# Two convolutions and a block code on eight cores: held outputs moved among the half-precision steps, earlier loads of x, later memsets of pads, ScalarE's chunk operations in quarters

## The chip, the cores and the metric

The kernel runs on all 8 cores of one Trainium2 chip. A time is device microseconds of the slowest core. A core has five engines that run their own instruction streams and wait for each other by semaphores: TensorE (PE; its weight loads are PEld), VectorE (DVE), ScalarE (ACT), GpSimd (POOL) and SyncE (SP), which here only issues DMAs.

## The reference

```python
out = relu(conv3x3(x, w1) + b1)                  # 16 images, 16 channels, 512 x 512
y = conv3x3(out, w2) + b2 + x                    # layer 0
left = pad(y[..., :W - 1], 1 on the left); xc = y - left          # layer 1
lsb = power of two from max |xc|;  q = round(xc / lsb) * lsb
# image 0 only (d = ...[0]): in each 8 x 8 block, channels 0 and 1 and a constant are the base;
# r = the other channels' least squares fit on the base, quantised; where the squared error is
# at most 10 and the block isn't flat, r replaces q
return rr + left                                  # rr of image 0 is added to every image
```

The step `lsb` needs the largest difference over the whole tensor. The kernel guesses it from a part, goes on with the guess, and checks at the end, by half-precision convolutions with an error bound over everything, that the guess holds; where it doesn't, a second program in the same launch does all of it exactly. With these inputs that second program is skipped.

## The kernel before, in words

Each core owns 64 of the 512 rows. The images are taken two by two (a pair is two images of one half of the 16; 8 pairs), and two pairs are a group. Work is cut into numbered steps, and each engine has a loop over the step number `t` in which it issues its share of several steps; what an engine does in an iteration is thus a fixed order, and only semaphores make it wait.

- Steps 0 to 19, *exact*: the ten tiles of seven rows of pairs 0 and 1. x is split into a high and a low half of fp32 precision (`high` on ScalarE makes `xh`, `low` on GpSimd makes `xl` from x and `xh`), `conv` on TensorE does 18 matmuls (lines 949, 951, 953) for the first convolution of step t and 18 for the second one of step t − 4. Between them stand the ReLU, its low half (`low` on VectorE, line 1266) and a *seam copy* by DMA (`copy_seam`, line 545) of the rows that neighbouring tiles share. `y_of` on VectorE adds x, `diff_of` (line 1256) forms the differences, `max_of` their largest. The outputs of these 20 steps can't be finished yet, since `rr` isn't known: `hold` stores them in `y_scratch`. They are the *held outputs*. Differences of pair 0 go to `d_scratch` (`store_diff`, lines 569 and 570). The guess is stored by line 676.
- Steps 20 to 475, *half precision*: per group 57 tiles of eight rows of both pairs, for the check. GpSimd loads x as f16 into a ring of `XG` slots (`load_quad`, line 728; a *quad* is one such tile of a group, for two steps). TensorE does `sweep` (lines 979 to 997), ScalarE the ReLU (`bounded_relu`, 865 or 861) and then `y` (`bounded_y`, 871, in four slots), GpSimd its differences (`bounded_diff`, 735, in four slots), and VectorE takes the largest of x (`check_x`, 1273) and of the differences (`check_diff`, 1281), once per two steps. TensorE works at most two steps ahead of ScalarE in each of two PSUM halves, ScalarE's `y` waits until GpSimd is done with the `y` of four before, and GpSimd waits for VectorE's check of the two before.
- Among these steps the code of image 0 is computed in four *chunks* of 128 columns, 72 steps apart (`chunk_at`, the first starts at step 52). A chunk has twelve stages, six steps apart: in stage 2 ScalarE rounds (lines 932 and 935), stage 3 GpSimd and VectorE form products and sums, 4 to 8 the fit, in stage 9 ScalarE squares the error (917) and VectorE sums it and chooses (`chunk_work`, lines 1118 to 1235), in stage 10 ScalarE scales (928), in stage 11 SyncE stores to `rr_scratch`. The chunks lie in the space of `xt`, x's ring of the exact steps.
- Steps 476 to 535, *exact* again: the ten tiles of the other six pairs, now with `rr` at hand: `load_result` (lines 555 and 556), the addition `result` on GpSimd (716), `store` (560).
- The held outputs: `load_final` (622 to 624) brings one back with its part of `rr`, VectorE adds (1456), `store_final` (629) stores it. `final_at` gives the step of each; the load is issued by SyncE at that step, VectorE adds two steps later, the store is issued four steps later. Their space, `fr` and `fy`, is that of `h16`, the ReLU output of the half-precision steps, so `load_final` waits until those are over.

SyncE issues in program order and stands at the first wait that isn't met. So does each other engine. `load_x` (lines 536 to 539) is issued two steps ahead of its step.

The lines that set the places:

```python
XG_AHEAD = 5                                    # line 72
self.quad_at = {q.at - 2 - XG_AHEAD: q for q in self.quads}          # line 148
self.final_at = {final + apart * v: v for v in range(HELD)}          # line 153
if t and t + XAHEAD < N and steps[t + XAHEAD].exact:                 # line 672
    load_x(steps[t + XAHEAD])
```

## Time and profile before

| | us |
|---|---|
| median of three runs | 2020.1 (2017.54 to 2021.32) |
| the profiled execution | 2014.88 |
| its span, the slowest core (core 2) | 2013.1 |
| spans of the other cores | 1988.6 to 2007.6 |
| TensorE busy | 1890.5 (94%) |
| VectorE busy | 1562.2 (78%) |
| GpSimd busy | 1447.5 (72%) |
| ScalarE busy | 1352.4 (67%) |

The page shows one execution on core 2. The busy shares are means over three stretches with different limits: exact steps until about 200 us, half-precision steps until about 1428 us, exact steps to the end. They are told apart by the view that gives busy time by stretch, by the waits of a stretch (who waited for whom; "SPq" is SyncE's queue), and by the timeline (instructions of an engine in order of time, with the idle time before each and what ended it). The granted clock is TensorE's, 1.00 being 2.4 GHz and 0.50 being 1.2 GHz.

### The profile page before, as it was taken

To read this page: it belongs to the slowest core of one execution; us is meant where nothing else is said; L and a number is where in the kernel's file an instruction comes from. 1 tells how busy PE (TensorE), PEld (TensorE's weight loads), DVE (VectorE), ACT (ScalarE), POOL (GpSimd) and SP (SyncE) were. 2 spreads that over 40 slices of the span, in tenths; PEclk is the share of its full clock that TensorE was granted. 3 is DMA by queue.
4 is the path that set the end of the run, shared out by engine and by line. 5 is a ranking of instruction groups with operands and counts; after the bars stand their busy time and mean duration, and the time that the engine had idled before them with its cause. 6 is when DMAs were issued, how large, how long until landed. Compare 5 with 4: busy or idle time off the path is not lost.

```text
span 2013.1 us, 63483 instructions; the slowest of 8 cores (1988.6 to 2013.1 us)
## 1 busy us (share of the span) xinstructions
PE 1890.5 (94%) x28140; PEld 1088.7 (54%) x28140; DVE 1562.2 (78%) x989; ACT 1352.4 (67%) x1316; POOL 1447.5 (72%) x900
## 2 busy tenths in 40 slices
PE   7997999999999999999999999999999999987995
PEld 5875544444444444444444444444587777766884
DVE  3654799989798989888899888888487686756566
ACT  4543488887788788878887888888754454454451
POOL 4222388898799899989998888888665565554663
PEclk8999999999999999999999999999999899999998
DMA  4569576668666966776678777677168777776563
GB/s 113 141 152 159 100 121 108 97 98 136 92 101 97 139 98 102 105 126 100 91 117 139 107 106 104 103 105 107 42 183 240 215 212 211 223 213 178 158 171 109
DMA packets 194055, 267.77 MB, mean 133 GB/s; under 512 B 27474, under 2 KB 152946, under 8 KB 193778
## 3 DMA queue, kind: packets, MB, share of 16 engines
q0 software_dynamic: 120384, 119.55, 40.9%
q1 hardware_dynamic: 73112, 144.10, 26.6%
q8 instruction: 225, 3.69, 0.7%
q14 instruction: 52, 0.43, 0.1%
q10 hardware_dynamic: 282, 0.00, 0.0%
HBM read 316.23 MB, written 57.17 MB: 185 GB/s over the span
## 4 chain that ended last, share of the span: by engine, by line
PE 32%; POOL 26%; issue 20%; DVE 15%; DMA 3%; ACT 1%; SPq 1%; POOLq 0%; ACTq 0%; DVEq 0%
PE P L979 11%; POOL early_a L735 10%; PE P L988 7%; POOL ot_a L716 6%; DVE most_d_a L1281 6%; POOL xl_a L706 6%; DVE most_x_a L1273 5%; PE P L949 4%; PE P L951 4%; PE P L953 4%; POOL x_a L728 3%; PE P L997 2%; DMA d_scratch<-diff_a 2%; DMA xt_a<-in_x 1%; DVE st_a L1109 1%
## 5 line engine op out<-in xcount | busy, mean ns | idle before, releaser
L735 POOL TENSOR_TENSOR early_a<-y_a 128x1024 f16<-128x1024 f16 x448 | 848.6, 1903 | 189.4 <-ACT y_a L871 149.2
L979 PE MATMUL P<-h_a,w_a 64*64 64x512 f16 x5376 | 670.3, 381 | 24.8 <-ACT y_a L871 14.7
L979 PE MATMUL P<-x_a,w_a 64*64 64x512 f16 x5472 | 682.6, 381 | 4.6 <-issue 4.6
L1281 DVE TENSOR_REDUCE most_d_a<-early_a 128x1 f32<-128x2048 f16 x224 | 511.4, 2283 | 131.2 <-POOL early_a L735 130.6
L865 ACT ACTIVATE h_a<-P,bias 128x1024 f16<-128x1024 f32 x400 | 445.1, 1113 | 198.8 <-PE P L988 195.6
L1273 DVE TENSOR_REDUCE most_x_a<-x_a 128x1 f32<-128x2048 f16 x228 | 518.7, 2277 | 0.1
L871 ACT ACTIVATE y_a<-P,bias2w_a 128x1024 f16<-128x1024 f32 x448 | 498.8, 1113 | 16.1 <-POOL early_a L735 16.0
L979 PEld LDWEIGHTS P<-h_a,w_a 64*64 64x64 f16 x5376 | 267.5, 106 | 391.4 <-issue 212.4
L988 PE MATMUL P<-h_a,w_a 64*32 64x512 f16 x5376 | 446.2, 381 | 0.5 <-issue 0.5
L706 POOL TENSOR_TENSOR xl_a<-xt_a,xh_a 128x1024 fp32r<-128x1024 f32 x80 | 195.0, 2437 | 332.5 <-ACT xh_a L822 315.0
L997 PE MATMUL P<-x_a,w_a 64*32 64x512 f16 x3584 | 423.9, 382 | 1.5 <-issue 1.5
L988 PE MATMUL P<-x_a,w_a 64*32 64x512 f16 x5424 | 376.2, 377 | 3.5 <-PE P L979 1.8
L988 PEld LDWEIGHTS P<-h_a,w_a 64*32 64x32 f16 x5376 | 155.9, 90 | 240.2 <-issue 186.0
L1266 DVE SCALAR_TENSOR_TENSOR h_a<-P,h_a 128x1024 fp32r<-128x1024 f32 x80 | 97.8, 1222 | 231.9 <-ACT h_a L850 231.8
L979 PEld LDWEIGHTS P<-x_a,w_a 64*64 64x64 f16 x5472 | 264.4, 106 | 15.9 <-issue 10.7
L949 PE MATMUL P<-xh_a,w1h 128*128 128x512 f32 x480 | 199.4, 415 | 48.2 <-POOL xl_a L706 40.3
L1256 DVE TENSOR_TENSOR diff_a<-yt_a 128x1024 f32<-128x1024 f32 x80 | 169.6, 2120 | 60.6 <-DMA d_scratch<-diff_a 60.6
L850 ACT ACTIVATE h_a<-P 128x1024 fp32r<-128x1024 f32 x80 | 82.0, 1025 | 194.9 <-PE P L953 194.7
L949 PE MATMUL P<-h_a,w2h 128*128 128x512 f32 x480 | 191.7, 399 | 17.4 <-DMA h_a<-h_a 15.6
L951 PE MATMUL P<-xl_a,w1h 128*128 128x512 f32 x480 | 196.8, 410 | 0.0
L953 PE MATMUL P<-xh_a,w1l 128*128 128x512 f32 x480 | 196.4, 409 | 0.0
L951 PE MATMUL P<-h_a,w2h 128*128 128x512 f32 x480 | 191.3, 399 | 0.0
(123 smaller groups left out, 2136.1 us busy)
## 6 DMA issues: line engine op xcount, KB each, us to landing
x_a<-in_x POOLq DMA_DIRECT2D x228, 512.0 KB, 5.6
xt_a<-in_x SPq DMA_DIRECT2D x80, 384.0 KB, 4.8
out<-ot_a SPq DMA_DIRECT2D x60, 512.0 KB, 4.1
rt_a<-rr_scratch SPq DMA_DIRECT2D x60, 192.0 KB, 3.4
xt_a<-in_x SPq DMA_DIRECT2D x160, 64.0 KB, 4.7
y_scratch<-yt_a SPq DMA_DIRECT2D x20, 512.0 KB, 4.8
h_a<-y_scratch SPq DMA_DIRECT2D x20, 512.0 KB, 3.5
out<-h_a SPq DMA_DIRECT2D x20, 512.0 KB, 5.4
```

Of the source, the lines that this page charges most:

```text
L706: nc.gpsimd.tensor_tensor(out=data(xl, u.e % 2), in0=xt[:, u.e % XR, :, :], in1=data(xh, u.e % 2).bitcast(F32), op=ALU.subtract).then_inc( ...
L735: nc.gpsimd.tensor_tensor(out=d16[:, u.m % DC, :, :], in0=y[:, :, 1:W + 1], in1=y[:, :, 0:W], op=ALU.subtract).then_inc(bd_done, 1)
L865: nc.scalar.activation(to, z, ACT.Relu, bias=p.bias1[:, 2:3]).then_inc(bh_done, 1)
L871: nc.scalar.activation(y16[:, u.m % YC, :, 1:W + 1], bank(P2, u.s), ACT.Identity, bias=bias2w[:, 0:1]).then_inc(by_done, 1)
L949: nc.tensor.matmul(out, wh[:, k, :], high[:, slot, at:at + W], start=False, stop=False, skip_group_check=True)
L951: nc.tensor.matmul(out, wh[:, k, :], low[:, slot, at:at + W], start=False, stop=False, skip_group_check=True)
L953: last = nc.tensor.matmul(out, wl[:, k, :], high[:, slot, at:at + W], start=False, stop=(k == 2), skip_group_check=True)
L979: mm = nc.tensor.matmul(P[to, :], w[rows, k, :], src[rows, k:k + W], start=k == 0, stop=False, skip_group_check=True)
L988: mm = nc.tensor.matmul(P[to, :], w[rows, k, :], src[rows, k:k + W], start=False, stop=k == 2, skip_group_check=True)
L997: mm = nc.tensor.matmul(P[to, :], w[rows, :], src[rows, 1:1 + W], start=False, stop=True, skip_group_check=True)
L1273: nc.vector.tensor_reduce(most_x[:, quad.n:quad.n + 1], quad_x(quad), op=ALU.max, axis=AX.XY, apply_absolute_value=True).then_inc(bx_check ...
L1281: nc.vector.tensor_reduce(most_d[:, g:g + 1], d, op=ALU.max, axis=AX.XYZ, apply_absolute_value=True).then_inc(bd_checked, 1)
```

## The change

Held outputs: `MAIN` gets another `final`, 338 in place of 481, and `apart` 7 in place of 2, so they are loaded, added and stored between steps 338 and 475. Their space is now `rt` and `ot`, which the exact steps with results use, and those wait for the held outputs' end. `load_final` no longer waits for the half-precision convolutions.

x: the f16 ring gets eight slots and loads are issued one step sooner; the first seven are issued at steps 4, 6, ... 16. The first three exact x loads after the half-precision steps (`again`) are issued six steps sooner.

Pads: the memsets of the pads of `h16`, `x16` and `y16` move into iteration 1 of GpSimd's loop; VectorE's first wait no longer includes them, TensorE's first half-precision step now does.

ScalarE's chunk operations: each of lines 917, 928, 932 and 935 becomes four operations on a quarter of the columns, in four steps in a row; those who wait for one now count four.

```diff
-XG, HC, YC, DC = 7, 6, 4, 4
-XG_AHEAD = 5
+XG, HC, YC, DC = 8, 6, 4, 4
+XG_AHEAD = 6
+EARLY_QUAD = 4
...
-        self.quad_at = {q.at - 2 - XG_AHEAD: q for q in self.quads}
+        self.quad_at = {EARLY_QUAD + 2 * q.n if q.n < XG - 1 else q.at - 2 - XG_AHEAD: q for q in self.quads}
+        again = [u.s for u in self.exact if u.s > 2 and not self.steps[u.s - 3].exact and self.steps[u.s - 3].s > 0]
+        self.x_at = {}
+        for u in self.exact:
+            self.x_at.setdefault(u.s - XAHEAD - (EARLY_X if u.s in again else 0), []).append(u)
...
-FINALS = HELD + 2 * SWEEPS * GROUPS + LAG + 1
+FINALS = HELD + LAG + 6 + BASE_LEAD + 3 * 72 + 66 + 4
...
-            base=HELD + LAG + 6, final=FINALS, stretch=6, spacing=72, apart=2)
+            base=HELD + LAG + 6, final=FINALS, stretch=6, spacing=72, apart=7)
...
+    fr = rt if flag is None else sb("fr", [128, 2, W])
+    fy = ot if flag is None else sb("fy", [128, 2, 2, W])
...
+    def pieces(t, ago):
+        size = 8 // PARTS
+        for part in range(PARTS):
+            k = plan.chunk_at.get(t - ago * plan.stretch - (part if plan.stretch > 1 else 0))
+            if k is not None:
+                yield k, slice(size * part, size * part + size), part
...
+            if flag is None and HELD <= u.o < HELD + RR:
+                sp.wait_ge(f_done, HELD)
...
-            sp.wait_ge(c_raw, k + 1)
+            sp.wait_ge(c_raw, PARTS * (k + 1))
...
-                    sp.wait_ge(by_conv, 2 * len(plan.bounded))
...
+            if flag is None and HELD <= u.o < HELD + OR:
+                pool.wait_ge(f_stored[i], HELD // 2 * 16)
...
-                if chunk_at(t, 9) is not None:
-                    k = chunk_at(t, 9)
+                for k, r, part in pieces(t, 9):
                     act.wait_ge(c_err, k + 1)
-                    nc.scalar.activation(cp[:, 1, :, :], cp[:, 1, :, :], ACT.Square).then_inc(c_err2, 1)
+                    nc.scalar.activation(cp[:, 1, r, :], cp[:, 1, r, :], ACT.Square).then_inc(c_err2, 1)
...
                 if u.k == 0:
                     pe.wait_ge(w16_ready, 1)
+                    pe.wait_ge(edges, 4)
...
             if chunk_at(t, 9) is not None:
                 k = chunk_at(t, 9)
-                dve.wait_ge(c_err2, k + 1)
+                dve.wait_ge(c_err2, PARTS * (k + 1))
```

How the order of instructions changes is shown at three places. The first is ScalarE at stage 9 of a chunk: `h_a` is the ReLU of a half-precision step, `y_a` its `y`, and `xt_a` the chunk. Before:

```order
L871 ACTIVATE y_a<-P,bias2w_a 128x2x512 [waits bd_done_a,by_conv_a]
L917 ACTIVATE xt_a<-xt_a 128x1024 [waits c_err_a]
L865 ACTIVATE h_a<-P,bias 128x2x512 [waits by_conv_a,bz_conv_a]
L871 ACTIVATE y_a<-P,bias2w_a 128x2x512 [waits bd_done_a,by_conv_a]
L865 ACTIVATE h_a<-P,bias 128x2x512 [waits by_conv_a,bz_conv_a]
```

and now:

```order
L888 ACTIVATE y_a<-P,bias2w_a 128x2x512 [waits bd_done_a,by_conv_a]
L933 ACTIVATE xt_a<-xt_a 128x256 [waits c_err_a]
L882 ACTIVATE h_a<-P,bias 128x2x512 [waits by_conv_a,bz_conv_a]
L888 ACTIVATE y_a<-P,bias2w_a 128x2x512 [waits bd_done_a,by_conv_a]
L933 ACTIVATE xt_a<-xt_a 128x256 [waits c_err_a]
L882 ACTIVATE h_a<-P,bias 128x2x512 [waits by_conv_a,bz_conv_a]
L888 ACTIVATE y_a<-P,bias2w_a 128x2x512 [waits bd_done_a,by_conv_a]
L933 ACTIVATE xt_a<-xt_a 128x256 [waits c_err_a]
L882 ACTIVATE h_a<-P,bias 128x2x512 [waits by_conv_a,bz_conv_a]
L888 ACTIVATE y_a<-P,bias2w_a 128x2x512 [waits bd_done_a,by_conv_a]
L933 ACTIVATE xt_a<-xt_a 128x256 [waits c_err_a]
```

The last quarter stands three ReLUs and three `y` behind the place of the whole operation. VectorE's sum of the squares, which waits for all four (`c_err2`), keeps its place in VectorE's order.

The second is VectorE at a held output's addition. Before, among the exact steps (`h_a` here is the space of `h16`, `f_in` tells of the loads):

```order
L1266 SCALAR_TENSOR_TENSOR h_a<-P,h_a 128x2x512 [waits h_high_a]
L1246 TENSOR_TENSOR yt_a<-P,xt_a 128x2x512 [waits added_a,conv2_done_a]
L1261 TENSOR_REDUCE maxes_a<-diff_a 128x1 [waits y_diff_a]
L1456 TENSOR_TENSOR h_a<-h_a 128x1024 [waits f_in1_a]
L1256 TENSOR_TENSOR diff_a<-yt_a 128x1024 [waits y_done_a]
```

and now, among the half-precision steps:

```order
L1296 TENSOR_REDUCE most_d_a<-early_a 128x1 [waits bd_done_a]
L1288 TENSOR_REDUCE most_x_a<-x_a 128x1 [waits bx_in7_a]
L1471 TENSOR_TENSOR ot_a<-ot_a,rt_a 128x1024 [waits f_in0_a]
L1296 TENSOR_REDUCE most_d_a<-early_a 128x1 [waits bd_done_a]
L1288 TENSOR_REDUCE most_x_a<-x_a 128x1 [waits bx_in0_a]
```

The addition stood behind an exact step's largest difference and now stands between a check of x and a check of differences.

The third is GpSimd at the end of the first exact stage (`xl_a` is x's low half, `x_a` the f16 ring, `early_a` a half-precision difference). Before:

```order
L706 TENSOR_TENSOR xl_a<-xt_a,xh_a 128x2x512 [waits x_high_a] x2
L728 DMA x_a<-in_x 128x4x512
L706 TENSOR_TENSOR xl_a<-xt_a,xh_a 128x2x512 [waits x_high_a]
L728 DMA x_a<-in_x 128x4x512 x4
L735 TENSOR_TENSOR early_a<-y_a 128x1024 [waits by_done_a]
```

and now:

```order
L745 DMA x_a<-in_x 128x4x512
L721 TENSOR_TENSOR xl_a<-xt_a,xh_a 128x2x512 [waits x_high_a] x2
L745 DMA x_a<-in_x 128x4x512
L752 TENSOR_TENSOR early_a<-y_a 128x1024 [waits by_done_a] x2
L745 DMA x_a<-in_x 128x4x512 [waits bx_checked_a,by_conv_a]
```

The four loads in a row behind the last `xl` are one; the others stand earlier, between the `xl` of steps 5 to 17.

## Rows read from the trace of the kernel before

**Rows 1.** Spans and granted clock of the cores

```profile
core 0: 2007.3 us, clock 0.981
...
core 2: 2013.1 us, clock 0.976
```

**Rows 2.** Busy us by stretch: PE, PEld, DVE, ACT, POOL, clock, DMA

```profile
1100.00:1420.00 320.00, 319.46 (x6916) 142.94 (x6912) 277.17 (x125) 267.46 (x263) 275.55 (x184) 1.00 0.68 102
```

**Rows 3.** The same view, two stretches of the second exact stage

```profile
1508.00:1845.00 337.00, 313.36 (x1292) 249.37 (x1292) 235.62 (x168) 161.84 (x154) 192.69 (x72) 0.96 0.75 218
1866.00:1966.00 100.00, 100.00 (x428) 80.42 (x428) 63.73 (x61) 48.81 (x46) 63.93 (x23) 0.99 0.61 166
```

**Rows 4.** Who TensorE waited for, 1508 to 1845: us, times, longest

```profile
PE P L949 <- POOL xl_a L706: 23.0, 10, 3.6
```

**Rows 5.** Who SyncE's queue waited for, the same stretch

```profile
SPq L622 <- DMA out<-h_a: 92.1, 18, 6.4
```

**Rows 6.** Who TensorE waited for, 240 to 1100 us

```profile
PE P L979 <- ACT y_a L871: 14.7, 13, 2.2
...
PE P L979 <- DMA x_a<-in_x: 5.6, 3, 2.8
```

**Rows 7.** TensorE in order of time: start, us, operation, idle before

```profile
199.90 0.77 PE L949 MATMUL P<-h_a,w2h 128*128 128x512 f32 x1 [11.32 <-DMA h_a<-h_a]
```

**Rows 8.** Line 949 alone, core 2: us, PE (count), PEld (count), clock, DMA

```profile
1508.00:1845.00 337.00, 175.07 (x431) 83.40 (x431) 0.96 0.75 218
1866.00:1966.00 100.00, 56.36 (x142) 26.86 (x143) 0.99 0.61 166
```

**Rows 9.** Line 949 alone, core 0

```profile
1508.00:1845.00 337.00, 178.35 (x443) 84.44 (x443) 0.98 0.76 224
```

**Rows 10.** VectorE in order of time around 1484 us

```profile
1484.09 2.41 DVE L1456 TENSOR_TENSOR h_a<-h_a 128x1024 f32<-128x1024 f32 x1
```

**Rows 11.** GpSimd in order of time around 1484 us

```profile
1483.01 2.41 POOL L706 TENSOR_TENSOR xl_a<-xt_a,xh_a 128x1024 fp32r<-128x1024 f32 x1 [4.92 <-ACT xh_a L822]
1485.38 3.40 POOL L716 TENSOR_TENSOR ot_a<-yt_a,rt_a 128x1024 f32<-128x1024 f32 x1
```

**Rows 12.** GpSimd in order of time, fourth chunk

```profile
1039.79 1.89 POOL L735 TENSOR_TENSOR early_a<-y_a 128x1024 f16<-128x1024 f16 x1 [0.60 <-DVE most_d_a L1281]
```

**Rows 13.** ScalarE in order of time, fourth chunk

```profile
1030.79 1.05 ACT L917 ACTIVATE xt_a<-xt_a 128x1024 f32<-128x1024 f32 x1
...
1037.58 1.11 ACT L871 ACTIVATE y_a<-P,bias2w_a 128x1024 f16<-128x1024 f32 x1
...
1041.69 1.45 ACT L861 ACTIVATE h_a<-P,bias1m_a,clear_a 128x512 f16<-128x512 f32 x2 [0.44 <-PE P L988]
1043.03 1.12 ACT L871 ACTIVATE y_a<-P,bias2w_a 128x1024 f16<-128x1024 f32 x1
1044.25 1.44 ACT L861 ACTIVATE h_a<-P,bias1m_a,clear_a 128x512 f16<-128x512 f32 x2
```

**Rows 14.** DMA issues, 1040 to 1075 us: count, KB each, median us to landing

```profile
x_a<-in_x POOLq DMA_DIRECT2D x8, 512.0 KB, 8.1
```

**Rows 15.** GpSimd in order of time, end of the first exact stage

```profile
171.02 3.01 POOL L728 DMA_DIRECT2D x_a<-in_x  x4
```

**Rows 16.** VectorE in order of time, end of the first exact stage

```profile
185.31 1.22 DVE L1256 TENSOR_TENSOR diff_a<-yt_a 128x1024 f32<-128x1024 f32 x1 [9.31 <-DMA d_scratch<-diff_a]
...
214.05 1.22 DVE L1256 TENSOR_TENSOR diff_a<-yt_a 128x1024 f32<-128x1024 f32 x1 [20.73 <-DMA d_scratch<-diff_a]
```

**Rows 17.** DMA issues, 160 to 195 us

```profile
guess_scratch<-guess_a SPq DMA_DIRECT2D x1, 0.4 KB, 21.2
```

**Rows 18.** ScalarE in order of time, half-size operations of the base

```profile
254.47 0.63 ACT L924 ACTIVATE ab_a<-db_a 128x512 bf16<-128x512 f32 x1
```

**Rows 19.** VectorE in order of time, fourth chunk

```profile
1033.78 1.21 DVE L1118 TENSOR_REDUCE st_a<-xt_a 128x16 f32<-128x1024 f32 x1
...
1037.38 2.27 DVE L1281 TENSOR_REDUCE most_d_a<-early_a 128x1 f32<-128x2048 f16 x1
```

More of the change, by code:

```diff
@@ L69 @@
 XAHEAD = 2
+EARLY_X = 6
 XL = 3
-XG, HC, YC, DC = 7, 6, 4, 4
-XG_AHEAD = 5
+XG, HC, YC, DC = 8, 6, 4, 4
+XG_AHEAD = 6
+EARLY_QUAD = 4
 LOADS = 1
@@ L86 @@
 CHUNKS = NW
+PARTS = 4
 BASE_LEAD = 22
@@ L327, in run_stage @@
     pb = sb("pb", [128, 3, 8, GW])
-    if flag is not None:
-        fr = sb("fr", [128, 2, W])
-        fy = sb("fy", [128, 2, 2, W])
+    fr = rt if flag is None else sb("fr", [128, 2, W])
+    fy = ot if flag is None else sb("fy", [128, 2, 2, W])
     spark = sb("spark", [128, 1])
@@ L393, in run_stage @@
         h16 = sb("h16", [128, HC, TW], F16)
-        idle = h16[:, :, :].rearrange("p s w -> p (s w)").bitcast(F32)
-        fr = idle[:, 0:2 * W].rearrange("p (s w) -> p s w", s=2)
-        fy = idle[:, 2 * W:6 * W].rearrange("p (s i w) -> p s i w", s=2, i=2)
         zero = h16[:, 0, 16:16 + W]
@@ L671, in _ @@
                     store_diff(steps[u])
-                if t and t + XAHEAD < N and steps[t + XAHEAD].exact:
-                    load_x(steps[t + XAHEAD])
+                if t:
+                    for u in plan.x_at.get(t, []):
+                        load_x(u)
                 if flag is None and t == 2 * GUESS + LAG + 2:
@@ L757, in _ @@
             nc.gpsimd.memset(guess[:, :], 0.0).then_inc(edges, 1)
-            if flag is None:
-                for at in range(0, TW, PITCH):
-                    nc.gpsimd.memset(h16[:, :, at:at + 16], 0.0)
-                for at in range(0, 16 + XG * 4 * PITCH, PITCH):
-                    nc.gpsimd.memset(x16[:, at:at + 16], 0.0)
-                nc.gpsimd.memset(y16[:, :, :, 0:1], 0.0).then_inc(edges, 1)
-                pool.wait_ge(edges, 4)
             for t in range(N + LAG + 4):
@@ L767, in _ @@
                     low(steps[t + 1])
+                if flag is None and t == 1:
+                    for at in range(0, TW, PITCH):
+                        nc.gpsimd.memset(h16[:, :, at:at + 16], 0.0)
+                    for at in range(0, 16 + XG * 4 * PITCH, PITCH):
+                        nc.gpsimd.memset(x16[:, at:at + 16], 0.0)
+                    nc.gpsimd.memset(y16[:, :, :, 0:1], 0.0).then_inc(edges, 1)
+                    pool.wait_ge(edges, 4)
                 if t in plan.quad_at:
@@ L771, in _ @@
                     k = chunk_at(t, 3)
-                    pool.wait_ge(c_quant, k + 1)
+                    pool.wait_ge(c_quant, PARTS * (k + 1))
                     if k:
@@ L924, in _ @@
                     nc.scalar.activation(ab[:, :, :, :], db[:, :, :, :], ACT.Copy, bias=-MAGIC).then_inc(b_quant, 1)
-                if chunk_at(t, 10) is not None:
-                    k = chunk_at(t, 10)
+                for k, r, part in pieces(t, 10):
                     act.wait_ge(c_chosen, k + 1)
-                    nc.scalar.activation(cd[:, k % 2, :, :], cd[:, k % 2, :, :], ACT.Copy, scale=lsb).then_inc(c_raw, 1)
-                if chunk_at(t, 2) is not None:
-                    k = chunk_at(t, 2)
+                    nc.scalar.activation(cd[:, k % 2, r, :], cd[:, k % 2, r, :], ACT.Copy, scale=lsb).then_inc(c_raw, 1)
+                for k, r, part in pieces(t, 2):
                     act.wait_ge(c_in, 48 * (k + 1))
-                    nc.scalar.activation(cd[:, k % 2, :, :], cd[:, k % 2, :, :], ACT.Copy, bias=MAGIC, scale=inv
+                    nc.scalar.activation(cd[:, k % 2, r, :], cd[:, k % 2, r, :], ACT.Copy, bias=MAGIC, scale=inv
                                          ).then_inc(c_scaled, 1)
-                    act.wait_ge(c_scaled, k + 1)
-                    nc.scalar.activation(cd[:, k % 2, :, :], cd[:, k % 2, :, :], ACT.Copy, bias=-MAGIC
+                    act.wait_ge(c_scaled, PARTS * k + part + 1)
+                    nc.scalar.activation(cd[:, k % 2, r, :], cd[:, k % 2, r, :], ACT.Copy, bias=-MAGIC
                                          ).then_inc(c_quant, 1)
@@ L1197, in chunk_work @@
                 k = chunk_at(t, 3)
-                dve.wait_ge(c_quant, k + 1)
+                dve.wait_ge(c_quant, PARTS * (k + 1))
                 sums(link, G3, cd[:, k % 2])
@@ L1393, in _ @@
                 weights(*SETS[1])
-            dve.wait_ge(edges, 3 if flag is not None else 4)
+            dve.wait_ge(edges, 3)
             for t in range(N + LAG + 5):
```

## The prediction

> **What bounds the kernel now.** I read the spans of the cores first: core 2 ends last, at 2013.1 us, and core 0 stands at 2007.3 [rows 1]. The profiled execution took 2014.88 us, 1.8 more than that span and 5.2 less than the median of the runs, 2020.1. The sum below is made against the profiled execution, and the difference is then taken off the median.
>
> Next the stretches. TensorE is the bound nearly everywhere: between 1100 and 1420 us, in the half-precision steps when no chunk is under way, it is busy 319.46 of 320 us [rows 2], so whatever delays it there is lost. In the second exact stage there are two different stretches: from 1866 to 1966 it is busy all 100 us, but from 1508 to 1845 only 313.36 of 337, at a mean clock of 0.96 against 0.99 [rows 3]. That stretch is the one in which the held outputs are loaded, added and stored. The reader should see there that TensorE waits 23.0 us, 10 times, for `xl`, GpSimd's low half of x [rows 4], and that SyncE's queue stands 92.1 us, 18 times, at line 622, the load of a held output, until the store of an earlier one has landed [rows 5]. Loads of x stand behind that in the same queue. Once the held outputs are over, these stalls are over too.
>
> Third, the waits in the half-precision steps: 14.7 us for `y` from ScalarE, 5.6 us for x in half precision [rows 6]. Fourth, the end of the first exact stage, where TensorE stands 11.32 us for a seam copy [rows 7].
>
> **The change part by part.**
>
> *Held outputs, out of the second exact stage.* What goes is the difference between the two stretches. Line 949's weight loads count steps: 143 in the 100 undisturbed us and 431 in 337 us on core 2 [rows 8]. 431 take 301.4 us at the undisturbed pace, so 35.6 us are lost there. Core 0 has 443 [rows 9], so it loses 27.2. Without that loss core 2 would end at 1977.5 and core 0 at 1980.1: the last core comes from 2013.1 to 1980.1, and the gain is **33 us**. Bounds: 17, half of it, if x itself lands late there (a rival below), and 36, core 2's own loss.
>
> *The same 20 outputs among the half-precision steps, from step 338 on, seven apart.* VectorE gets 20 additions with both inputs in SBUF. One of them started at 1484.09 and took 2.41 us, because GpSimd's operation begun at 1483.01 ran until 1485.42; it ran for the 1.08 us after that, and GpSimd's next operation took 3.40 instead of 2.41 [rows 10, 11]. So an addition costs VectorE 1.1 us plus the rest of GpSimd's operation, and GpSimd 1.0. In the half-precision steps GpSimd's difference takes 1.89 us [rows 12] and it is busy 86% [rows 2], so the mean wait is about 0.8 and an addition 1.9: 20 of them are 38 us. A half-precision step is 2.56 us (from one ReLU to the next, 1041.69 to 1044.25 [rows 13]), so 19 times 7 steps are 341 us, in which VectorE, idle 42.8 of 320 us [rows 2], has 46 us to spare. GpSimd gives 20 of its 47. It fits, and an output comes back only every 18 us. Bounds: nothing, or 20 times the 0.5 by which a 2.41 us addition exceeds that mean, 10 us. I take **2 us lost**, near nothing, because the next row on the path, ScalarE's `y`, leans on a GpSimd result that is old by then. The rule of the Trainium skill that speaks against this (GPSIMD Engine Reference, Specifications) is that GpSimd shares its SBUF interface with VectorE and contends with a VectorE instruction that has two SBUF inputs; the 2.41 us agree. By the rule alone every addition meets GpSimd where that is busiest; what it would do at its worst is the last rival below.
>
> The transfers that go with it (a load of 512 and 224 KB and a store of 512 KB per output) now run beside the half-precision loads. When SyncE's three x loads of 512 KB each ran beside them, eight such loads landed in a median of 8.1 us [rows 14]; they are now issued six steps, 15 us, before they are needed. I count nothing, and keep the price for a rival.
>
> *Half-precision x sooner, with eight slots, and the first seven spread over steps 4 to 16.* Before, GpSimd issued four 512 KB loads in a row at 171.02 [rows 15]. VectorE then waited 9.31 us for the store of a difference, until 185.31 [rows 16], the seam copy behind it came late, and TensorE stood until 199.90 [rows 7]. SyncE's store of the guess takes 21.2 us to land [rows 17]; the store of a difference behind it held VectorE another 20.73 us, to 214.05 [rows 16], and TensorE's last exact convolution waits for that. The first of these two stalls goes; the second stays and only starts earlier, by the 9.31 us. With that and a little of what single loads cost at steps 13 to 17, I take **11 us gained**. Low bound 3, if seven loads beside the first steps each delay an x load; high 16, if the guess lands sooner in emptier queues. The three waits for x later (5.6 us) get a step more of lead: **4 us gained**, 0 to 7.
>
> *ScalarE's chunk operations in quarters.* A whole one takes 1.05 us for 1024 columns [rows 13], and one of half the size 0.63 [rows 18]; a quarter is then 0.42 by the same slope, so four cost 1.7. ScalarE is idle 52.5 of 320 us [rows 2], 0.42 per step, so the single quarters (squares, scaling back) are hidden. The two of the rounding, 0.9 per step, are not; over four steps they exceed the room about as much as the two whole ones did at once. I take **1 us gained** of the 14.7, 0 to 4.
>
> But the change adds a wait. VectorE sums the squares in the same step as before, and the last quarter now stands three steps later on ScalarE. In the fourth chunk VectorE is ready at 1033.78 and starts at once [rows 19]; the fourth quarter would follow the `y` that starts at 1037.58 [rows 13], so it ends near 1039.1. That is a wait of 5.3 us. Queued behind it on VectorE is the check of a difference, at 1037.38 before [rows 19]: 1042.7, done at 1045.0. GpSimd's next difference waits for that check (1039.79, with a wait of 0.60 even now) [rows 12]: 1045.0 to 1046.9. ScalarE's `y` of 1043.03 [rows 13] needs that slot: 1046.9 to 1048.0. TensorE's step that needs this `y` would start where the next ReLU does, at 1044.25 [rows 13]: 3.8 us late. In three of the four chunks the geometry is this; in the third it falls on the end of a group, where two steps have no `y`, and is covered. After a stall the clock falls: over 337 us 0.96 granted means 8%, 27 us, at the lower level (1.2 GHz), 2.7 us for each of the 10 stalls [rows 4], which costs 1.35 us each. So 3 times 5.15, **16 us lost**. Bounds: 0 if the buffers take it up, 22 if the third chunk stalls too and its drop is longer.
>
> *The rest.* The first x loads after the half-precision steps only keep their place: SyncE has nothing to wait for ahead of them before, and now the earlier place keeps them in front of the last held output. The memsets (2 us of GpSimd) move behind the third `xl`, into GpSimd's wait for the next x. Both nothing, one us either way.
>
> Sum: −33 + 2 − 11 − 4 − 1 + 16 = **−31**, so 1983.9 for the profiled execution and **1989 us** against the median.
>
> **The rivals.**
>
> *The new wait does not reach TensorE.* For it: VectorE is idle 13% of the quiet half-precision stretch [rows 2], room in which a lag could be made good before anyone needs it. Against it: here GpSimd waits for VectorE's check already [rows 12], so there is no room at this place. Without the 16 us: 1973.
>
> *The second exact stage keeps half of its loss.* Ten stalls for `xl` could come from x landing late in busy queues and not from SyncE's queue standing still; 0.75 of the DMA engines' time is taken there against 0.61 [rows 3]. Against it: the shares leave room in both. Half of 33 is 16: 2005.
>
> *Bursts make half-precision x late.* Each held output brings 1.25 MB at once. TensorE's three waits for half-precision x are 1.9 us each [rows 6]. If every second output costs such a wait, without a drop of the clock, that is 19 us: 2008. Against it: the landing of 8.1 us leaves half of the lead.
>
> *Slower: VectorE becomes the bound among the half-precision steps.* One mechanism, at the 20 additions: each meets GpSimd's operation at its start and the check behind it is late, so GpSimd, ScalarE and TensorE are late in turn. It decides from the point where an addition takes over 46/20 = 2.3 us on average, since then VectorE has no idle time left to recover in. Then each costs TensorE the addition's 1.9 us and the 1.35 of the clock, 65 us in all, less the 2 counted: 2052. Against it stands the mean of 1.9.
>
> **How the numbers follow.** The forecast gets 0.57, its own range 1977 to 2001. The wait that is taken up gets 0.21 (1973), the half loss 0.10 (2005), the bursts 0.08 (2008), VectorE as the bound 0.04 (2052). What is counted at nothing can add a few us either way, so the range is 1968 to 2008. A measurement of this kernel tells about 0.2%, 4 us, from no change. Only the last rival and the upper tail of the bursts reach 2016: faster 0.94, same 0.02, slower 0.04.
>
> **What would show it.** In the new profile: line 622's wait gone from the second exact stage, and its steps at 8.4 us throughout; if stalls for `xl` remain, the first step is wrong. Around the sums of squares, VectorE waiting about 5 us for ScalarE, and three times a TensorE wait of 3 to 5 us for `y`; if these are absent, the new wait was taken up. The additions at 1.1 to 3.0 us with no TensorE wait beside them. VectorE's 9.3 us wait gone, the 20 us one still there. A time above 2008 would mean that the half-precision steps became longer.

## The result, and the profile after

The changed kernel takes a median of 1999.75 us (1995.19 to 2002.4, four runs) against 2019.73 (2017.54 to 2021.32, four runs): a ratio of 0.990, 95% interval 0.988 to 0.992. It is faster by 20 us where 31 were forecast, and the time lies in the forecast's range. (In some executions the cores of one die run at a lower clock, whatever the kernel; ratios, ranges and means over several runs leave those out.) The profiled execution took 2002.4 us. Its last core is now core 0, from which the lines below come unless another is named:

```profile
core 0: 2000.6 us, clock 0.982
core 1: 1997.5 us, clock 0.981
core 2: 1987.7 us, clock 0.986
```

The second exact stage did what was forecast. These are the two stretches of stage views [rows 3], the first one moved a little because the stage begins later (columns: stretch, length, then busy us and instructions of PE, PEld, DVE, ACT and POOL, clock, DMA share, GB/s):

```profile
1550.00:1850.00 300.00, 292.06 (x1253) 235.40 (x1251) 209.58 (x149) 159.40 (x151) 193.81 (x70) 0.99 0.60 164
1866.00:1966.00 100.00, 100.00 (x431) 80.56 (x430) 71.65 (x66) 48.30 (x47) 61.31 (x24) 1.00 0.58 159
```

The held outputs' bytes are gone (DMA 0.75 to 0.60). The 36 steps that had them take 302.0 to 302.1 us on every core, 8.4 a step; before they took 322.4 to 338.2. The wait of SyncE's queue [rows 5] is gone with them. The 8 us that TensorE still loses in the first stretch are one wait of 8.24 us, until 1850.3, for a low half of x behind GpSimd's reduction over the partitions, which both kernels have.

The half-precision stretch, 1100 to 1420 us, is where the gain was given back. The answer to [rows 2], and TensorE's waits in that stretch (us in total, times, longest):

```profile
1100.00:1420.00 320.00, 305.81 (x6480) 133.84 (x6472) 289.00 (x134) 250.82 (x247) 263.43 (x174) 1.00 0.91 168
```

```profile
PE P L993 <- issue: 5.9, 9, 1.6
PE P L1002 <- issue: 5.0, 7, 1.5
PE P L1011 <- issue: 2.5, 2, 1.3
```

On this core TensorE was busy 319.64 of 320 us before; now 305.81. It waits for no x and no `y` here. Of its 14.2 us of idle time 13.4 are marked "issue": the engine waited for nothing that the profile shows. The DMA share rose from 0.70 to 0.91.

The added wait of VectorE shows as forecast, too: in order of time, the fourth chunk's sum of squares (start, duration, operation, idle before it), and the three stalls of TensorE for `y`, in the first, second and fourth chunk:

```profile
1039.41 1.22 DVE L1133 TENSOR_REDUCE st_a<-xt_a 128x16 f32<-128x1024 f32 x1 [7.11 <-ACT xt_a L933]
```

```profile
454.84 0.63 PE L993 MATMUL P<-h_a,w_a 64*64 64x512 f16 x2 [3.53 <-ACT y_a L888]
...
650.73 0.41 PE L993 MATMUL P<-h_a,w_a 64*64 64x512 f16 x2 [3.72 <-ACT y_a L888]
...
1048.51 0.64 PE L993 MATMUL P<-h_a,w_a 64*64 64x512 f16 x2 [3.81 <-ACT y_a L888]
```

To compare runs I take six measures of each profiled execution as means over the eight cores, read from the starts of line 963's matmuls (949 before) and from TensorE's idle time by cause. *First stage* is the start of its last second convolution; *sweep* is from there to the first matmul of the second exact stage; *36 steps* is that stage's steps 10 to 46, counted from its start; *issue* and *y* are TensorE's idle time of these kinds between 240 and 1430 us; *half clock* is the time at the lower clock there. The last column isn't from the profile: it is the mean of the eight cores' spans over all runs of a kernel (31 for before, 3 to 9 for the others), since one execution scatters. The two profiles of the kernel with held outputs back, 2.7 apart, differ by 5.2 us in the first stage and 3.5 in the sweep; and the profiled execution of the changed kernel is the longest of its four by this mean (1987.0 to 1992.2).

| kernel | first stage | sweep | 36 steps | issue | y | half clock | cores, all runs |
|---|---|---|---|---|---|---|---|
| before | 215.9 | 1212.2 | 330.1 | 12.3 | 13.5 | 7.7 | 2005.9 |
| changed | 205.5 | 1243.8 | 302.1 | 28.1 | 23.1 | 20.9 | 1989.7 |
| no held outputs | 208.1 | 1225.8 | 302.0 | 18.1 | 22.4 | 19.2 | 1975.3 |
| their transfers alone | 206.0 | 1252.7 | 302.1 | 36.2 | 23.5 | 24.7 | 2001.8 |
| their additions alone | 206.3 | 1223.9 | 302.1 | 15.6 | 23.6 | 19.7 | 1976.8 |
| whole operations | 207.2 | 1229.7 | 302.1 | 26.3 | 12.7 | 10.9 | 1981.9 |
| sums later | 206.4 | 1234.0 | 302.0 | 25.4 | 15.6 | 13.9 | 1983.0 |
| additions two steps later | 206.7 | 1233.7 | 302.1 | 22.8 | 22.9 | 15.8 | 1987.8 |
| quads late | 210.6 | 1241.3 | 302.1 | 25.8 | 22.7 | 21.6 | 1995.4 |
| held outputs back, 2.7 apart | 209.6 | 1213.1 | 304.7 | 14.4 | 12.7 | 12.6 | 1971.2 |
| before, 2.7 apart | 214.8 | 1214.0 | 304.9 | 13.2 | 13.6 | 10.8 | 1979.9 |

The sweep became 31.6 us longer, where the forecast's terms for it (2, −4, −1 and 16) make 13. That is the whole question.

### The profile page after: what moved, and what is told of

Same layout as the page of the kernel before. It is cut to its first block, busy times and chain, and to the rows that moved or that the text cites. A ratio compares the mean times of both kernels' runs of the same rounds, so it can differ in the third digit from the quotient of the medians.

```text
span 2000.6 us, 63532 instructions; the slowest of 8 cores (1981.6 to 2000.6 us)
## 1 busy us (share of the span) xinstructions
PE 1887.4 (94%) x28140; PEld 1079.7 (54%) x28140; DVE 1564.8 (78%) x989; ACT 1358.8 (68%) x1364; POOL 1457.8 (73%) x904
## 4 chain that ended last, share of the span: by engine, by line
PE 41%; POOL 28%; issue 16%; DVE 10%; DMA 2%; ACT 2%; SPq 1%; POOLq 0%; ACTq 0%; DVEq 0%
PE P L993 16%; POOL early_a L752 11%; PE P L1002 10%; POOL ot_a L733 7%; POOL xl_a L721 6%; PE P L963 4%; PE P L965 4%; PE P L967 4%; DVE most_d_a L1296 3%; DVE most_x_a L1288 3%; PE P L1011 2%; POOL x_a L745 2%; DMA d_scratch<-diff_a 1%; ACT y_a L888 1%; DMA xt_a<-in_x 1%
## 5 line engine op out<-in xcount | busy, mean ns | idle before, releaser
L993 PE MATMUL P<-h_a,w_a 64*64 64x512 f16 x5376 | 677.3, 383 | 34.4 <-ACT y_a L888 24.3
L993 PE MATMUL P<-x_a,w_a 64*64 64x512 f16 x5472 | 689.8, 383 | 5.6 <-issue 5.6
L1002 PE MATMUL P<-h_a,w_a 64*32 64x512 f16 x5376 | 451.5, 383 | 5.5 <-issue 5.5
L1011 PE MATMUL P<-x_a,w_a 64*32 64x512 f16 x3584 | 427.9, 384 | 3.2 <-issue 3.0
L1002 PE MATMUL P<-x_a,w_a 64*32 64x512 f16 x5424 | 382.0, 380 | 10.1 <-issue 8.2
L963 PE MATMUL P<-xh_a,w1h 128*128 128x512 f32 x480 | 192.9, 402 | 23.5 <-POOL xl_a L721 15.5
L963 PE MATMUL P<-h_a,w2h 128*128 128x512 f32 x480 | 191.0, 398 | 10.6 <-ACT P L847 8.8
L733 POOL TENSOR_TENSOR ot_a<-yt_a,rt_a 128x1024 f32<-128x1024 f32 x60 | 183.5, 3058 | 18.3 <-DVE yt_a L1261 15.6
L965 PE MATMUL P<-xl_a,w1h 128*128 128x512 f32 x480 | 191.8, 400 | 0.0
L967 PE MATMUL P<-xh_a,w1l 128*128 128x512 f32 x480 | 191.5, 399 | 0.0
```

The costliest lines, as they stand in the source:

```text
L733: nc.gpsimd.tensor_tensor(out=ot[:, i, :, :], in0=yt[:, u.e % YR, :, 0:W], in1=r, op=ALU.add).then_inc(added, 1)
L963: nc.tensor.matmul(out, wh[:, k, :], high[:, slot, at:at + W], start=False, stop=False, skip_group_check=True)
L965: nc.tensor.matmul(out, wh[:, k, :], low[:, slot, at:at + W], start=False, stop=False, skip_group_check=True)
L993: mm = nc.tensor.matmul(P[to, :], w[rows, k, :], src[rows, k:k + W], start=k == 0, stop=False, skip_group_check=True)
L1002: mm = nc.tensor.matmul(P[to, :], w[rows, k, :], src[rows, k:k + W], start=False, stop=k == 2, skip_group_check=True)
L1011: mm = nc.tensor.matmul(P[to, :], w[rows, :], src[rows, 1:1 + W], start=False, stop=True, skip_group_check=True)
```

## The experiments

### What the held outputs cost in the sweep: none, transfers alone, additions alone

The first run leaves the held outputs out:

```diff
-                if stage_of(plan.final_at, t, 0) is not None:
+                if flag is not None and stage_of(plan.final_at, t, 0) is not None:
                     load_final(plan.final_at[t])
...
```

with the same condition at the addition and the store, and without the waits for them.

> The 20 held outputs are neither loaded nor added nor stored (they are left out of the result); all else is as in the changed kernel. The measure is the sweep, here the stretch from TensorE's last exact second convolution of the first stage to its first exact convolution of the second stage: a mean of 1212 us over the cores before, 1244 in the changed kernel; and TensorE's gaps marked issue between 240 and 1430 us, 12 us on average before, 28 after. Theory A, the forecast's account: held outputs cost the sweep 2 us and the three waits for y with their clock cost 16, so the sweep stays at 1238 to 1244, the gaps marked issue near 28, and the three waits of 3.5 to 3.8 us stay. Theory B, the price is the held outputs' transfers, through TensorE's gaps marked issue: the gaps fall to about 12 and the sweep to 1218 to 1228. Theory C, the price is VectorE's additions: the sweep falls as far, but then the waits for y fall with it, 24 to below 18 us, and the gaps marked issue stay. The whole time under B or C: 1975 to 1985.

The second keeps the transfers; the store waits for the loads instead of the addition:

```diff
+            if flag is None:
+                sp.wait_ge(f_in[v % 2], 48 * (v // 2 + 1))
+            else:
+                sp.wait_ge(f_done, v + 1)
-            sp.wait_ge(f_done, v + 1)
             sp.dma_start(p.out[u.pair, u.b], fy[:, v % 2, :, :]).then_inc(f_stored[v % 2], 16)
```

> The held outputs are loaded and stored, but VectorE's 20 additions are left out (so these outputs lack the code's part). A: sweep 1240 to 1244, as VectorE's room was enough. B: gaps marked issue stay at about 28 and the sweep at 1238 to 1244, within 4 us of the changed kernel. C: the sweep falls by 15 or more, to 1218 to 1228.

The third keeps VectorE's additions on buffers that stay in SBUF (the outputs' set to zero once), and leaves loads and stores out by the same condition as the first.

> VectorE's 20 additions run at the same steps on buffers that stay in SBUF, without any of the loads and stores (these outputs are left out). A: sweep 1240 to 1244. B: gaps marked issue near 12 and the sweep at 1218 to 1228, like the run without held outputs. C: the sweep stays at 1236 to 1244 with the gaps marked issue near 28.

Measured, as ratios to the kernel before: 0.982 (0.978 to 0.986) without held outputs, 0.985 (0.982 to 0.989) with the additions alone, 0.996 (0.994 to 0.998) with the transfers alone. Sweep and issue stand in the table. The additions alone cost nothing (1223.9 against 1225.8). The transfers alone cost 27 us, more than both together and more than theory B expected. They aren't the same transfers at the same places: SyncE has no steps of its own among the half-precision steps, and what held it back in the changed kernel was a store's wait for its addition. There an output follows every 17 to 22 us, until 1450 us; without additions every 8 to 12 us (the last after 18), and on core 0 all is over at 1293. In the stretch 1100 to 1290 this run moves 217 GB/s (a packet's whole time counts where it starts, so the share can pass 1):

```profile
1100.00:1290.00 190.00, 170.54 (x3572) 74.28 (x3555) 142.71 (x65) 138.64 (x136) 142.45 (x96) 1.00 1.05 217
```

So the same outputs cost more when they come faster: 19.5 idle us in 190, where the changed kernel has 14.2 in 320. TensorE's waits from 1100 to 1420, first of the run without held outputs (a single row), then of transfers alone, then of additions alone:

```profile
PE P L998 <- PE P L989: 0.4, 2, 0.2
```

```profile
PE P L1005 <- issue: 10.6, 7, 3.1
PE P L996 <- issue: 8.0, 7, 2.4
PE P L1014 <- issue: 1.9, 2, 1.0
```

```profile
PE P L993 <- issue: 0.4, 1, 0.4
PE P L1002 <- PE P L993: 0.4, 2, 0.2
```

Theory B stands, and theories A and C fall: in this stretch the gaps marked issue come and go with the transfers, and the 18 us of the sweep's price (1243.8 less 1225.8; 14 by the last column) go when the transfers go. One of B's numbers failed: the gaps between 240 and 1430 us were to fall to about 12 us and fell to 18.1 and 15.6. What stays lies nearly all before 1100 us, where the chunks are worked on. And the gaps make up 10 of the 18 us (28.1 less 18.1); `y` and the clock make up 1.5 more, and where the rest lies is open.

Why should a transfer empty TensorE? Its instructions are DMA transfers too, and the view of the DMA queues lists them as q8 beside the data. The queues of the stretch 1100 to 1420 (packets, MB, share of 16 engines), the kernel before and then the changed one:

```profile
q0 software_dynamic: 32335, 32.10, 68.9%
q8 instruction: 56, 0.92, 1.1%
```

```profile
q0 software_dynamic: 30876, 30.67, 68.0%
q1 hardware_dynamic: 7520, 22.25, 21.5%
q8 instruction: 51, 0.84, 1.0%
```

An instruction packet is 16 KB. TensorE ran 6480 matmuls and 6472 weight loads on 51 of them, 254 instructions each; the kernel before, which hardly stood there, took one every 5.7 us (56 in 320). The Trainium skill (Runtime: NRT & Kernel Launch, Instruction fetch mechanics) says that the instruction memory is refilled in 16 KiB blocks of 256 instructions, and that crossing a block is mostly hidden. The size agrees. Hidden it was before in this stretch (at most 0.7 us marked issue on any core); beside these transfers it is not.

One gap, followed in the trace of the changed kernel. In order of time on TensorE:

```profile
1128.75 0.39 PE L1002 MATMUL P<-h_a,w_a 64*32 64x512 f16 x1 [1.48 <-issue]
```

and the queues from 1125.5 to 1128.6 us:

```profile
q1 hardware_dynamic: 343, 1.08, 93.3%
q0 software_dynamic: 50, 0.05, 12.1%
q8 instruction: 1, 0.02, 2.0%
```

SyncE's queue, which carries the held outputs, takes 93% of the engines there. One instruction packet starts at 1126.5, 7.9 us after the one before it; the gap ends 2.3 us after its start. That is the pattern: on the eight cores there are 78 such gaps of over 0.5 us between 1100 and 1430; 75 of them end 2.1 to 3.0 us after an instruction packet has started, and that packet started a median of 7.3 us after its forerunner, where the median of all packets there is 6.1. At a moment taken at random an instruction packet has started 2.1 to 3.0 us ago in 18% of the cases. Without held outputs there are 4 such gaps, with the additions alone 5, before 1; with the transfers alone 113, of which 112 end so. The packet is late ahead of the gap, so it isn't late because TensorE stood. That the packet waits in a DMA engine behind data is the reading that fits; the trace doesn't show in which engine a packet stands, so this last link is argued and not shown.

The kernel before has the same gaps in other places, where SyncE moves much data. Core 0 from 850 to 890 us, when the fourth chunk is loaded:

```profile
850.00:890.00 40.00, 34.20 (x728) 14.98 (x720) 35.66 (x18) 28.90 (x29) 29.91 (x22) 1.00 0.93 146
```

Of the 5.8 us of idle time 5.7 are marked issue. Between 240 and 1100 us the kernel before has 70 gaps of over 0.5 us on its eight cores, and 67 end 2.1 to 3.0 us after an instruction packet has started; without held outputs it is 95 of 95. So the 12 to 18 us that stay without held outputs bear the same mark.

### The same bytes, meant to be spread

```diff
-                if stage_of(plan.final_at, t, 4) is not None:
-                    store_final(plan.final_at[t - 4])
+                if stage_of(plan.final_at, t, 5) is not None:
+                    store_final(plan.final_at[t - 5])
...
+                if stage_of(plan.final_at, t, 2) is not None:
+                    load_code(plan.final_at[t - 2])
```

(`load_code` is the two loads of `fr` out of `load_final`; the addition stands at the fourth step.)

> Each held output's transfers are spread over its seven steps: y at its first step, the code's rows two steps on, the addition at the fourth and the store at the fifth, instead of the two loads at once and the store in the step of the next load. Same bytes, same bursts of x, same additions. Theory B1, an instruction transfer stands late behind several large transfers that are in flight together: the gaps marked issue fall from 28 to 15 to 20 us and the sweep from 1244 to 1230 to 1236. Theory B2, what counts is the bytes over the stretch: gaps 25 to 31, sweep 1240 to 1247.

The edit doesn't do that. A step holds SyncE back only where it waits for something, and between one store and the next it waits for nothing; so loads that are put two steps later in its program are still issued at once. SyncE in order of time, the changed kernel and then this run:

```profile
1120.20 0.34 SPq L643 DMA_DIRECT2D out<-ot_a  x1
1120.58 0.43 SPq L636 DMA_DIRECT2D ot_a<-y_scratch  x1
1121.06 1.00 SPq L637 DMA_DIRECT2D rt_a<-rr_scratch  x1
```

```profile
1117.97 0.34 SPq L646 DMA_DIRECT2D out<-ot_a  x1
1118.35 0.95 SPq L636 DMA_DIRECT2D ot_a<-y_scratch  x1
1119.35 0.76 SPq L640 DMA_DIRECT2D rt_a<-rr_scratch  x1
```

In both a store and the loads of the next output leave within 3 us, every 18 us or so. What differs is that the addition, and with it the whole pattern, comes two steps later.

Measured: ratio 0.988 (0.981 to 0.995), sweep 1233.7, issue 22.8. The sweep is 10 us shorter than the changed kernel's and falls in B1's range, but not for B1's reason, and over all runs the two differ by 2 us (1987.8 and 1989.7) where single runs of either scatter by 5 to 8. So this run tells neither theory from the other. What bears on them is the run with the transfers alone: the same 20 outputs, closer together, cost more, so bytes over the whole stretch are not all that counts. Whether really spreading them would remove the price was not measured.

### The wait that the quarters add: whole operations, and sums three steps later

```diff
-PARTS = 4
+PARTS = 1
```

> ScalarE's chunk operations are whole again, all else as in the changed kernel; so VectorE's sum of squares waits for one square, as before. Forecast's account: the waits of 3.53, 3.72 and 3.80 us for y go, and with each 1.35 us of clock: 15 us less, and 1 more for the roundings in one piece: time 1984 to 1988, sweep about 1230. Rival: the three waits are taken over by another stall at the same place (the room that was lost goes to the next buffer), then less than 6 us come back: 1994 or more.

```diff
+            late = t - (PARTS - 1 if plan.stretch > 1 else 0)
-            if chunk_at(t, 9) is not None:
-                k = chunk_at(t, 9)
+            if chunk_at(late, 9) is not None:
+                k = chunk_at(late, 9)
```

> ScalarE's operations stay in quarters, but VectorE sums the squares (and chooses) three steps later, when the fourth quarter is done. If the price of the quarters is the wait that they add (forecast's account), the sweep comes to what whole operations gave, a mean of 1230 us against 1244, and the waits for y to about 12 us against 23; the whole time 1984 to 1988. If it is ScalarE's longer work in quarters, the sweep stays within 5 us of 1244.

Measured: ratios 0.988 (0.984 to 0.992) and 0.988 (0.981 to 0.995), as against 0.990 of the changed kernel; sweeps 1229.7 and 1234.0 against 1243.8. TensorE's waits from 240 to 1430 us, the changed kernel first, then whole operations:

```profile
PE P L993 <- ACT y_a L888: 24.3, 22, 3.8
PE P L1002 <- issue: 13.6, 16, 2.2
PE P L993 <- issue: 13.5, 14, 3.5
```

```profile
PE P L993 <- issue: 16.7, 18, 4.3
PE P L993 <- ACT y_a L888: 10.9, 14, 1.7
PE P L1002 <- issue: 9.0, 10, 2.8
```

The three stalls are gone in both, whether the operations are whole or the sums later; so their cause is the wait, and the longer work of ScalarE in quarters is not. In the profiles the sweep gives back 14.1 us of the forecast's 15 with whole operations, and 9.8 with the sums later; waits for half-precision x come back a little (2.8 and 5.3 us on average, 0.1 in the changed kernel). Over all runs it is 8 and 7 us (last column). The expectations for the whole time, 1984 to 1988, failed: whole operations took 1991.8 to 1997.2 and sums later 1995.2 to 1997.9, and by the ratios neither is told from the changed kernel. The rival had 1994 or more, but by a stall taking the place of the three, and neither `y` nor issue rises. A time is that of the slowest core, and the issue gaps are uneven. In the profile of whole operations they are 16.4 us on core 1, which ends at 1964.5, and 35.7 on core 3:

```profile
core 1: 1964.5 us, clock 0.987
...
core 3: 1995.3 us, clock 0.983
```

Core 3 also began its sweep 10 us later than core 1. Of the 8 us that the mean gained, the last core has some 5 (medians 1994.6 and 1999.75).

### The early loads of half-precision x

```diff
-        self.quad_at = {EARLY_QUAD + 2 * q.n if q.n < XG - 1 else q.at - 2 - XG_AHEAD: q for q in self.quads}
+        self.quad_at = {q.at - 2 - XG_AHEAD: q for q in self.quads}
```

> Only the early start of the half-precision x loads is undone: the first seven are issued at steps 12 to 24 by the rule of the later ones, with the new eight slots and lead of six steps kept. Forecast's account: TensorE's last exact second convolution of the first stage starts 8 to 11 us later than in the changed kernel, at 213 to 217 us on average against 205.5, and the time rises by as much, to 2007 to 2011. Rival: the early start of the sums ahead was due to something else (the later memsets, emptier queues), then it stays below 209 and the time within 4 us of 2000.

Measured: ratio 0.994 (0.992 to 0.997), a median of 2006.9, 7 us above the changed kernel; the last second convolution at 210.6. The time is at the low end of the forecast's account, the convolution between the two. The mechanism is the forecast's: the wait of VectorE for a stored difference and TensorE's wait for the seam copy come back, as in [rows 7, 16]. First VectorE and then TensorE on core 2, in order of time:

```profile
176.82 1.23 DVE L1271 TENSOR_TENSOR diff_a<-yt_a 128x1024 f32<-128x1024 f32 x1 [8.67 <-DMA d_scratch<-diff_a]
...
204.36 1.22 DVE L1271 TENSOR_TENSOR diff_a<-yt_a 128x1024 f32<-128x1024 f32 x1 [19.54 <-DMA d_scratch<-diff_a]
```

```profile
185.76 0.76 PE L963 MATMUL P<-h_a,w2h 128*128 128x512 f32 x1 [6.09 <-DMA h_a<-h_a]
```

On the changed kernel's core 2 VectorE's waits at these places are 3.86 and 14.91 us, and TensorE doesn't wait for the seam. So the early start is worth some 5 us of the 10.4 by which the first stage became shorter, in single executions that scatter by as much; by the whole time it is 7. What is left comes with something else (eight slots, a lead of six steps, the later memsets) or is scatter. I did not separate them.

### Why the second exact stage lost time: the same place, wider apart

The forecast blamed SyncE's queue. Another account is that 20 additions and 25 MB in that stage cost what they cost. The held outputs go back to their old place and buffers, but 2.7 steps apart:

```diff
-            base=HELD + LAG + 6, final=FINALS, stretch=6, spacing=72, apart=7)
+            base=HELD + LAG + 6, final=FINALS, stretch=6, spacing=72, apart=2.7)
...
-        self.final_at = {final + apart * v: v for v in range(HELD)}
+        self.final_at = {final + int(apart * v): v for v in range(HELD)}
```

with `FINALS`, `fr` and `fy` as before, and `PARTS = 1`.

> The held outputs go back into the second exact stage and into the buffers of before, but on average 2.7 steps apart (before: 2), so that the store of an output is issued two or more steps ahead of the load that needs its buffer; ScalarE's operations are whole; the early loads of the changed kernel stay. Theory S, the second exact stage lost its 20 to 36 us to SyncE's queue standing still at the load until the store issued just ahead of it had landed: that wait is gone, the 36 steps take 302 to 306 us there too, the sweep takes 1208 to 1214, and the time is 1965 to 1974, below both kernels. Theory T, it lost them to the transfers and additions themselves, wherever they stand in that stage: the 36 steps take 315 us or more, the time is 1980 or more.

The profiled execution took 1971.6 us, another 1975.4, with 304.3 us for the 36 steps and a sweep of 1209.6 in the profile: theory S. For an interval the same kernel ran again:

> The kernel of the run with the held outputs back in the second exact stage, 2.7 steps apart, again, for an interval: ratio to the kernel before 0.975 to 0.980, 1965 to 1978 us, against 0.990 for the changed kernel.

1978.7 us (1976.9 to 1981.0, five runs), ratio 0.981 (0.979 to 0.983): faster than both kernels, but a little above what was expected. In the last experiment the kernel before gets the wider distance and nothing else:

> The kernel before with one number changed: held outputs on average 2.7 steps apart instead of 2; no other part of the change. Theory S (SyncE's queue stands still at the load until the store issued in the same step has landed): the wait at line 622 falls from 92 us to under 10, the 36 steps of the second exact stage take 303 to 308 us against a mean of 330, and the time is 1990 to 1998, ratio 0.986 to 0.990, as much as the whole change gave. Theory T (transfers and additions themselves): 36 steps of 315 us or more, ratio above 0.993.

1988.2 to 1991.1 us, ratio 0.987 (0.984 to 0.989). The wait at line 622 is gone from SyncE's list on core 0 (92.5 us before), and the 36 steps take 304.9 us: theory S. That one number is worth as much as the whole change. The stretch 1508 to 1790 us, which leaves out the reduction at the end, on core 0: before, before with 2.7, and the best kernel:

```profile
1508.00:1790.00 282.00, 263.76 (x1098) 209.65 (x1098) 195.79 (x140) 137.40 (x130) 166.30 (x63) 0.98 0.77 225
```

```profile
1508.00:1790.00 282.00, 280.17 (x1201) 224.87 (x1200) 220.55 (x146) 150.25 (x142) 189.16 (x69) 1.00 0.80 225
```

```profile
1508.00:1790.00 282.00, 281.08 (x1207) 225.92 (x1206) 221.84 (x152) 150.43 (x143) 194.14 (x68) 1.00 0.80 222
```

The DMA moves the same 222 to 225 GB/s in all three, and TensorE goes from 263.76 us busy to 280 and 281. TensorE's waits for `xl` in this stretch, before and best:

```profile
PE P L949 <- POOL xl_a L706: 18.2, 10, 2.9
```

```profile
PE P L964 <- POOL xl_a L724: 0.9, 1, 0.9
```

Transfers at this rate cost this stage almost nothing. What cost it 28 us is the place that [rows 5] show: with two buffers and two steps between outputs, the load of an output stands in the same step as the store that frees its buffer, right behind it, and SyncE's queue waits there with the loads of x behind it. ScalarE's longest wait for x in this stretch was 6.5 us before and is 3.8 with the wider distance alone. And no gap marked issue stands here on core 0. TensorE needs few instructions in these steps:

```profile
q1 hardware_dynamic: 22278, 62.42, 79.9%
q8 instruction: 10, 0.16, 0.3%
```

10 packets in 282 us in the best kernel's stretch, against 51 in 320 among the half-precision steps. The DMA share is lower too (0.80 against 0.91); no run separates the two.

## Why the prediction was right or wrong

- **Held outputs out of the second exact stage, −33.** Right: on cores 2 and 0 the 36 steps became 36.2 and 27.6 us shorter, where 35.6 and 27.2 were worked out (28 on average over the cores), and the cause, SyncE's queue, holds by the two runs with 2.7 steps.
- **The additions, +2.** Near nothing, as taken. They took 1.21 to 2.80 us, median 1.63, where a mean of 1.9 was estimated; VectorE did not become the bound. The rule cited from the Trainium skill (GPSIMD Engine Reference, Specifications) may set the longer ones, which no run separates; the additions cost the sweep nothing here.
- **The transfers beside the half-precision steps, 0.** This is the step that failed. They cost 18 us of sweep in the profiles, 14 over all runs. The forecast asked only whether x would land late, and x did not: TensorE's waits for it fell from 5.5 us to 0.1. The rival on bursts had the place and nearly the size (19 us), but the wrong victim: late were instructions. The trace of the kernel before showed it already: 12.3 us marked issue, at places such as 850 to 890 us, where TensorE is busy 34.2 of 40 us beside a DMA share of 0.93.
- **Earlier x, −11 and −4.** The sizes are right, −10.4 and −5.4, the first in part by luck. VectorE's first wait on core 2 did not go but fell from 9.31 to 3.86 us, the second did not stay but fell from 20.73 to 14.91, and the early start that was to shorten them is worth 5 to 7 us.
- **Quarters of the rounding, −1.** The waits for `y` without the three stalls (3.53 + 3.72 + 3.81 = 11.1) are 12.0 us against 13.5: right, and within what differs between cores.
- **The new wait, +16.** Place, number and length of the stalls are right: 3.8 us forecast, 3.53 to 3.81 measured, none in the third chunk, VectorE's wait 5.5 to 7.1 where 5.3 was worked out. Half-clock time fell by 10 us when they went, 5 us of time, a little over the 1.35 each. The sweep's price is 14.1 in the profiles and 8 over all runs, so 16 was too much; some 5 us reached the whole time of the run without them.
- **The last sign** was badly put: "a time above 2008 would mean that the half-precision steps became longer". They became 32 us longer, and the time is 2000. For the same reason the time in the forecast's own range (1977 to 2001), 1 us from its end, is no proof of the sum: 18 us were missing in it.

The terms with measured sizes are −28, −10.4, −5.4, −1.5, +14.1 and +18: −13. The mean of the core spans fell by 9.2 in the profiled executions, from 2001.4 to 1992.2, and by 16 over all runs, so what lies between is scatter as far as can be told. The last core fell by 12.5, from 2013.1 to 2000.6, and the medians by 20: the profiled execution of before lay 4.9 us below its median, that of the changed kernel 2.7 above.

## What to carry to other kernels

When a stage with bulk transfers is slow, read which queue stands still before moving the bytes: here the row of SyncE's wait at one line named a load placed right behind the store that frees its buffer, and a wider distance removed it at the same GB/s. Put bulk transfers beside the stage that needs few instructions: a stretch in which TensorE is 99.8% busy and takes 40 instructions per us lives on a steady flow of instruction packets, and "issue" in its waits is where a late one shows. A step number in a queue's program is no clock: with no wait between them, two transfers leave together however many steps lie between. A wait that is added behind split work stands where the profile's order of waits says, but its price from one execution of each kernel can be off by several us, and a gain in the mean of the cores reaches the time only if the last core has it.

## What the runs showed of the hardware

Instruction transfers can be what TensorE waits for. From 1100 to 1420 us on core 0 it was idle at most 0.8 us of 320 beside half-precision loads alone (101 to 103 GB/s, before and without the held outputs' transfers); with another 22 MB (168 GB/s) it lost 13.4 us in gaps marked issue. 75 of 78 such gaps on the eight cores, and 67 of 70 in the kernel before between 240 and 1100 us, end 2.1 to 3.0 us after an instruction packet has started, which came a median of 7.3 and 8.0 us after the one before it (all packets: 6.1 and 5.9). With 9 TensorE instructions per us in place of 40, the DMA engines carried 222 GB/s at a share of 0.80 and no such gap stood there.
